# A gated linear attention with its loop operands moved to PSUM, its summing matmuls made narrow and its LayerNorm split between GpSimd and ScalarE

## The chip, the cores and the metric

One core of one Trainium2 chip runs the whole program. Five engines work side by side: TensorE (PE), VectorE (DVE), ScalarE (ACT), GpSimd (POOL) and SyncE (SP), which here only issues DMAs. They wait for each other through semaphores. The metric is the device time of the program in microseconds (us), median of three runs.

## What is computed

The input has 16 sequences of 256 tokens with 256 features, in float32. Four blocks with residual follow each other: a first attention, a feed-forward block, a second attention (the "b" attention), and the feed-forward block again. Only the b attention is changed, and the preparation of its weights, which lies in the first feed-forward block. Its core, for 16 heads with 8 key and 16 value features each:

```python
gk = jax.nn.log_sigmoid(x @ Wgk1 @ Wgk2 + bgk2) / GATE_LOGIT_NORMALIZER
def step(S, inp):
    qt, kt, vt, gt = inp
    S = S * jnp.exp(gt)[..., None] + kt[..., None] * vt[..., None, :]
    ot = jnp.einsum('bhk,bhkv->bhv', qt, S)
    return (S, ot)
g = (x @ Wg).reshape(b, t, h, dv)
o = o * jax.lax.rsqrt(jnp.mean(o * o, axis=-1, keepdims=True) + EPS) * norm_w
o = o * (g * jax.nn.sigmoid(g))
return o.reshape(b, t, vd) @ Wo
```

x is the LayerNorm of the block's input. The recurrence over the 256 tokens is what makes it a scan.

## The kernel before

`attention_b` takes the 16 sequences one after another. A step c of its software pipeline holds the projections of sequence c, the recurrence of sequence c-2, the sum over keys of c-3, the normalising of the output of c-4 and the output projection of c-5. Each engine has its own `step(i, c)`, written by hand; what stands in it is issued in that order, and `need(...)` is a semaphore wait in it. Steps 0 to 6 are written out, then comes a loop of 4 steps per turn, then the rest.

In a step the work goes so. PE transposes the LayerNorm's output xn (L1257), ACT and DVE split it in a high and a low part (xt_hi L1326, xt_lo L1419), and PE projects with three products per weight (hi*hi, hi*lo, lo*hi; L1248) to the gate's low rank (gk), to k and q, to v and to the swish gate g: 42 matmuls of 256 columns. ACT makes the decay of the recurrence: z, its absolute value, Exp, Ln, then after DVE's log_sig (L1427) an Exp into the tile decay (L1345). v goes to DRAM (L1185) and comes back with each value row spread over the 8 keys of its head (L1198, 2 MB into kv). DVE multiplies 12 of the 16 value columns of kv by k (L1439, `DVE_V = 12`), POOL the other 4 (L1225). Then DVE runs the recurrence as 8 scans of 512 elements (L1453: state = decay * state + kv). POOL multiplies the states by q in two halves (L1231, named state<-state,q), and PE sums over the keys with `sum_keys`, one matmul of 128 output columns for each value column (L1302, 16 per step, float32). DVE and ACT normalise (L1469 to L1483), ACT and DVE split the result again (o_hi, o_lo L1432), PE projects it with Wo in 12 products (L1288), and DVE adds the residual (L1463).

The LayerNorm of the next sequence is DVE's bn_stats, a copy of the counts (stats_count, L1403), bn_aggr and an add of epsilon (L1407), POOL's power -0.5 (L1212), and DVE's xn in two instructions (L1413). ACT loads a function table whenever Silu, Exp and Ln follow one another; there are three loads in a step.

## Time and profile before

| what | us |
|---|---|
| median of 3 runs | 2318.7 (2315.51 to 2319.06) |
| the profiled execution | 2317.03, its span 2315.3 |
| first attention and first feed-forward block, to about | 1565 |
| b attention, about 1565 to 2080 | 515 |
| last feed-forward block, about 2080 to 2315 | 235 |

The profile's page gives for the whole span PE busy 87%, DVE 76%, ACT 56% and POOL 12%. That is a mean over blocks with different limits. The blocks are run one after another with a barrier between them, so the b attention has to be read by itself. In its 40 slices of the span, slices 28 to 35 belong to it: PE shows 4 to 6 tenths there, DVE 9, ACT 3 to 5 and POOL 5 to 6, and TensorE's granted clock 7 tenths of full speed against 9 or more elsewhere.

### The profile page before, as it was taken

How to read it: one execution, taken by the hardware profiler on the slowest of the kernel's cores; microseconds unless marked ns; L12 is line 12 of the kernel's file. 1: busy time of each engine (PE TensorE's matmuls, PEld its weight loads, DVE VectorE, ACT ScalarE, POOL GpSimd, SP SyncE). 2: the span in 40 equal slices, each digit the busy share in tenths (PEclk: the TensorE clock that was granted, in tenths of full speed). 3: DMA queues.
4: the chain of work that ended last, by engine and by line, in shares of the span. 5: the costliest groups of instructions: out<-in, count | busy, mean ns of one | idle time of the engine just before them, and what ended most of it. 6: DMA issues, size and time to landing. Idle time of an engine off the chain costs nothing. (4 is left out here: it accounts for less than half of the span.)

```text
span 2315.3 us, 43199 instructions
## 1 busy us (share of the span) xinstructions
PE 2012.8 (87%) x14980; PEld 1820.1 (79%) x14980; DVE 1760.3 (76%) x4466; ACT 1294.7 (56%) x2529; POOL 279.4 (12%) x118
## 2 busy tenths in 40 slices
PE   6999999999999999999999879994566666448998
PEld 5999999999999999999999768883455555446887
DVE  6787778777877877777777655554999999964555
ACT  6777777777777777777777533334344444322332
POOL 0000000000000000000000000002655555410000
PEclk8999999999999999999999999996777777778999
DMA  5000000000000000000000031105534444311111
GB/s 162 2 14 14 0 14 14 14 0 14 14 0 14 14 14 0 14 14 0 14 14 9 6 88 45 36 27 128 123 86 106 108 108 99 93 34 35 37 36 37
DMA packets 65028, 92.29 MB, mean 40 GB/s; under 512 B 9536, under 2 KB 59600, under 8 KB 62928
## 3 DMA queue, kind: packets, MB, share of 16 engines
q1 hardware_dynamic: 64976, 91.62, 14.7%
q8 instruction: 30, 0.49, 0.1%
q14 instruction: 22, 0.18, 0.0%
HBM read 70.63 MB, written 20.97 MB: 40 GB/s over the span
## 5 line engine op out<-in xcount | busy, mean ns | idle before, releaser
L395 ACT COPY a_qk<-a_qk_ps 128x512 f32<-128x512 f32 x256 | 150.4, 588 | 218.1 <-PE a_qk_ps L257 218.1
L532 DVE CUSTOM_DVE_ANT_0 a_at<-a_at_ps,a_at_mask 128x128 f32<-128x128 f32 (+1 forms) x512 | 162.7, 355 | 78.0 <-PE a_at_ps L339 77.6
L1453 DVE TENSOR_TENSOR_SCAN b_state<-b_decay,b_kv 128x512 f32<-128x512 f32 x128 | 212.7, 1730 | 0.3
L339 PE MATMUL a_at_ps<-a_phi 128*128 128x128 f32 (+1 forms) x1024 | 211.0, 329 | 0.0
L980 ACT ACTIVATE f_act_g<-f_gate_ps,f_gate_s 128x512 f32<-128x512 f32 x96 | 65.9, 686 | 247.7 <-PE f_up_ps L931 244.1
L397 ACT ACTIVATE a_ez<-a_qk_ps,a_phi_bn,a_phi_sn 128x512 f32<-128x512 f32 x256 | 201.3, 786 | 0.0
L399 ACT ACTIVATE a_z<-a_qk_ps,a_phi_b,a_phi_s 128x512 f32<-128x512 f32 x256 | 199.5, 779 | 0.0
L257 PE MATMUL a_qk_ps<-a_xt_hi,a_wq_hi 128*128 128x256 f32 x512 | 192.3, 376 | 3.3 <-DVE a_xt_lo L458 3.3
L502 DVE SCALAR_TENSOR_TENSOR a_at<-a_at,a_rden,a_prob 128x128 f32<-128x128 f32 (+1 forms) x512 | 190.6, 414 | 4.0
L1231 POOL TENSOR_TENSOR b_state<-b_state,b_q 128x2048 f32<-128x2048 f32 x32 | 157.1, 4908 | 155.1 <-DVE b_state L1453 155.1
L476 DVE SCALAR_TENSOR_TENSOR a_phi<-a_z,a_ez 128x512 f32<-128x512 f32 x256 | 174.5, 682 | 0.0
L1039 DVE SCALAR_TENSOR_TENSOR f_hid<-f_up_ps,f_up_s,f_act_g 128x512 f32<-128x512 f32 x80 | 60.0, 750 | 149.7 <-ACT f_act_g L980 149.7
L384 ACT CAST a_ot_hi<-a_o_ps 128x256 fp32r<-128x256 f32 x256 | 95.2, 372 | 130.8 <-PE a_o_ps L351 130.8
L405 ACT ACTIVATE a_ez<-a_ez 128x512 f32<-128x512 f32 x256 | 162.5, 635 | 0.0
L308 PE MATMUL a_wo_ps<-a_wo_hi,a_ot_hi 128*128 128x256 f32 x512 | 147.0, 287 | 11.8 <-DVE a_ot_lo L469 10.4
L243 POOL TENSOR_TENSOR a_rstd<-a_var_eps,a_half 128x2 f32<-128x2 f32 x16 | 11.2, 697 | 1183.2 <-DVE a_var_eps L446 1183.2
L351 PE MATMUL a_o_ps<-a_mt,a_v 128*128 128x256 f32 x512 | 153.4, 381 | 0.0
L520 DVE TENSOR_REDUCE a_rmax<-a_sc_ps 128x4 f32<-128x256 f32 x128 | 54.4, 425 | 126.2 <-PE a_sc_ps L320 126.2
L257 PE MATMUL a_v_ps<-a_wv_hi,a_xt_hi 128*128 128x256 f32 x512 | 144.4, 282 | 5.7 <-ACT a_v L410 2.9
L257 PE MATMUL a_v_ps<-a_wv_lo,a_xt_hi 128*128 128x256 f32 x512 | 146.4, 286 | 0.0
L257 PE MATMUL a_qk_ps<-a_xt_lo,a_wk_hi 128*128 128x256 f32 x512 | 144.4, 282 | 0.0
L257 PE MATMUL a_qk_ps<-a_xt_lo,a_wq_hi 128*128 128x256 f32 x512 | 143.9, 281 | 0.0
...
## 6 DMA issues: line engine op xcount, KB each, us to landing
b_kv<-b_values SPq DMA_DIRECT2D x16, 2048.0 KB, 12.8
...
```

Of the source, the lines that this page charges most:

```text
L257: last = nc.tensor.matmul(out, l(k), r(k), start=start and k == 0 and m == 0, stop=k == KT - 1 and m == 2)
L339: last = nc.tensor.matmul(at_ps[:, t * P:P + t * T], phi[:, n % 2, 0, t * P:(t + 1) * P], phi[:, n % 2, 1, 0:(t + 1) * P], start=True, sto ...
L351: nc.tensor.matmul(o_ps[:, 0:T], vn[:, 0], mt[:, n % 2, 0:T], start=False, stop=True, skip_group_check=True).then_inc(o_done, 1)
L395: nc.scalar.copy(qk[:, c % 2], qk_ps[c % 2][:]).then_inc(qk_copied, 1)
L397: nc.scalar.activation(ez[:, c % 2], qk_ps[c % 2][:], ACT.Relu, bias=phi_bn[:, h:h + 1], scale=phi_sn[:, h:h + 1]).then_inc(r_ready, 1)
L399: nc.scalar.activation(z1[:, c % 2], qk_ps[c % 2][:], ACT.Identity, bias=phi_b1[:, h:h + 1], scale=phi_s[:, h:h + 1]).then_inc(z1_ready, 1)
L405: nc.scalar.activation(ez[:, c % 2], ez[:, c % 2], ACT.Exp, scale=-1.0).then_inc(e_ready, 1)
L476: nc.vector.scalar_tensor_tensor(phi[:, n % 2], z1[:, n % 2], PHI_TOP, ez[:, n % 2], ALU.min, ALU.max)\
L502: last = nc.vector.scalar_tensor_tensor(at[:, n % 2, s], at[:, n % 2, s], rden[:, n % 2, t:t + 1], prob[:, n % 2, s], ALU.mult, ALU.add)
L532: last = nc.vector.tensor_tensor_reduce(at[:, n % 2, s], at_ps[:, s], at_mask[:, s], 1.0, 0.0, ALU.mult, ALU.add, den[:, t:t + 1])
L1231: pool.tensor_tensor(state[:, n % 2, vs], state[:, n % 2, vs], q[:, n % 4].unsqueeze(1).broadcast_to([P, DK, T]), ALU.mult)\
L1453: nc.vector.tensor_tensor_scan(state[:, n % 2, m:m + 2].rearrange("p v t -> p (v t)"), decay[:, n % 2].rearrange("p v t -> p (v t)"), kv[: ...
```

## The change

- Every DVE instruction of the loop that had two operands in SBUF gets one in PSUM. decay is a PSUM tile, single instead of double; ACT copies k into half of ms_ps (k_held), and DVE's kv product reads it there; the Ln of the gate goes to PSUM; the gating product reads o_ps directly; the correction of the root is computed in place in ms_ps. To have PSUM for it, v and g share one tile (vg_ps), v copied out before g is projected.
- `DVE_V` is 8 instead of 12: DVE's product has 2048 elements instead of 3072, POOL's 2048 instead of 1024. POOL does it a step earlier, and its two products with q come in two different steps.
- The copy of the counts is gone. The add of epsilon and the negative mean are POOL's, with the power and one product behind it (`power`: 4 instructions of 2 elements), and ACT makes xn. x_ln has 4 buffers.
- `sum_keys` has 32 columns: two matmuls per group of 32 output partitions, four groups, the same 16 matmuls in all. Wq and the others keep their three products; Wo is not split, so the output projection is 4 float32 matmuls instead of 12.
- The weights' preparation follows: 8 loads of Wo's rows and of norm_w instead of 16 each, DVE's masks in step 3 instead of 0 of the first feed-forward block, no split of Wo.

VectorE, from a step's second half on, before (the scans close the step; `x8` is eight of them):

```order
L1483 TENSOR_TENSOR b_on<-b_on,b_swish 128x512
L1419 TENSOR_TENSOR b_xt_lo<-b_xt_ps,b_xt_hi 128x512
L1400 BN_STATS b_stats<-b_x_ln 128x6 x2
L1403 COPY b_stats_count<-b_stats 128x2
L1405 BN_AGGR b_mv<-b_stats 128x2 x2
L1407 TENSOR_SCALAR b_var_eps<-b_mv 128x2
L1427 SCALAR_TENSOR_TENSOR b_log_sig<-b_z,b_z_abs 128x256
L1432 TENSOR_TENSOR b_o_lo<-b_on,b_o_hi 128x512
L1439 TENSOR_TENSOR b_kv<-b_kv,b_k 128x3072
L1413 TENSOR_SCALAR b_xn<-b_x_ln,b_mv,b_rstd 128x256 x2
L1453 SCALAR_TENSOR_TENSOR b_state<-b_decay,b_kv 128x512 x8
L1463 TENSOR_TENSOR b_y<-b_y_ps,b_x_res 128x512
```

VectorE, a whole step of the changed kernel:

```order
L1423 BN_STATS b_stats<-b_x_ln 128x6 x2
L1444 TENSOR_TENSOR b_on<-b_o_ps,b_swish 128x512
L1430 BN_AGGR b_mv<-b_stats 128x2 x2
L1450 SCALAR_TENSOR_TENSOR b_log_sig<-b_z,b_gk_ps 128x256
L1458 TENSOR_TENSOR b_kv<-b_kv,b_ms_ps 128x2048
L1463 SCALAR_TENSOR_TENSOR b_ms_ps<-b_ms_ps,b_rms_sq 128x256
L1466 SCALAR_TENSOR_TENSOR b_ms_ps<-b_ms_ps,b_rms 128x256
L1470 TENSOR_TENSOR b_on<-b_on,b_ms_ps 128x512
L1475 SCALAR_TENSOR_TENSOR b_state<-b_decay,b_kv 128x512 x6
L1434 TENSOR_TENSOR b_xt_lo<-b_xt_ps,b_xt_hi 128x512
L1475 SCALAR_TENSOR_TENSOR b_state<-b_decay,b_kv 128x512 x2
L1499 TENSOR_TENSOR b_y<-b_y_ps,b_x_res 128x512
```

The normalising now stands ahead of the scans, xt_lo two scans before their end, and xn, o_lo and the counts are gone.

TensorE, the end of a step before (the last output product, then the sums, and the next step's gk):

```order
L1288 MATMUL b_y_ps<-b_wo_hi,b_o_lo 128x256
L1302 MATMUL b_o_ps<-b_state,b_sum_keys 128x256 x8
L1257 MATMUL b_xt_ps<-f_ident,b_xn 128x128 x4
L1302 MATMUL b_o_ps<-b_state,b_sum_keys 128x256 x8
L1310 MATMUL b_ms_ps<-b_o_sq,b_mean_vals 128x256 x2
L1248 MATMUL b_gk_ps<-b_xt_hi,b_w_hi 16x256
```

TensorE, the same place of the changed kernel (it begins with the last product of g):

```order
L1257 MATMUL b_vg_ps<-b_xt_hi,b_w_lo 128x256
L1312 MATMUL b_gk_ps<-b_gk 128x256
L43 REGISTER_ALU
L1266 MATMUL b_xt_ps<-f_ident,b_xn 128x128 x4
L43 REGISTER_ALU
L1274 MATMUL b_o_ps<-b_state,b_sum_keys 32x256 x8
L1322 MATMUL b_ms_ps<-b_o_sq,b_mean_vals 128x256 x2
L1257 MATMUL b_kq_ps<-b_xt_hi,b_w_hi 128x256
```

The first half of the sums stands before g's products, behind gk's projection and the output projection; k and q are projected first of all.

The core of the diff; where only new lines stand, the old ones are in the listing above:

```diff
-        self.sum_keys = sb("sum_keys", [P, DK, BH, DK])
+        self.sum_keys = sb("sum_keys", [P, 2, 2 * BH])
 ...
-        DVE_V = 12
+        DVE_V = 8
 ...
-        x_ln = sb("x_ln", [P, TT, D])
+        x_ln = sb("x_ln", [P, 4, TT, D])
 ...
-        decay = sb("decay", [P, 2, 2, T])
 ...
+        xt_ps, kq_ps, vg_ps, gk_ps, decay = (ps(n, [P, 2, T]) for n in ("xt_ps", "kq_ps", "vg_ps", "gk_ps", "decay"))
 ...
+                    if b >= 4:
+                        sp.wait_ge(xn_ready, b - 3)
+                    sp.dma_start(x_ln[:, b % 4], tiles(x_in, b)).then_inc(xln_loaded[b % 4], 16)
 ...
+                load_ln(c + 4)
 ...
+            def power(i, k, par):
+                need(pool, ln_mv, i, TT * TURN, TT * k)
+                pool.tensor_tensor(var_eps[:], mv[:, :, 1], ln_eps[:], ALU.add).then_inc(ln_var, 1)
+                pool.tensor_tensor(mean_neg[:], mv[:, :, 0], minus[:], ALU.mult).then_inc(ln_var, 1)
+                need(pool, ln_var, i, 2 * TURN, 2 * k)
+                need(pool, xn_ready, i, TURN, k - 4)
+                pool.tensor_tensor(rstd[:, par], var_eps[:], half[:], ALU.pow).then_inc(ln_rstd, 1)
+                need(pool, ln_rstd, i, TURN, k)
+                pool.tensor_tensor(shift[:, par], mean_neg[:], rstd[:, par], ALU.mult).then_inc(ln_shift, 1)
 ...
+                if live(i, c - 3):
+                    query(i, c - 3, 1)
+                if live(i, c + 2):
+                    power(i, c + 3, (c + 2) % 4)
+                n = c - 1
 ...
+                if live(i, c - 2):
+                    query(i, c - 2, 0)
 ...
+            def sum_over_keys(i, n, a):
+                need(pe, qs_ready, i, 2 * TURN, 2 * n + a + 1)
+                for j in range(2):
+                    for g in range(4):
+                        last = nc.tensor.matmul(o_ps[32 * g:32 * (g + 1), a], bw.sum_keys[:, j],
+                                                state[:, n % 2, a * DK + 2 * g + j], start=j == 0, stop=j == 1)
+                return last
 ...
+                    project(kq_ps[:, 0], CK)
+                    project(kq_ps[:, 1], CQ).then_inc(kq_done, 1)
                     need(pe, swish_ready, i, TURN, c)
                     for a in range(VH):
+                        last = project(vg_ps[:, a], CV + a * P)
+                    last.then_inc(v_done, 1)
+                    need(pe, ls_ready, i, TURN, c)
+                    project(gk_ps[0:LR, 0], CR, LR).then_inc(gk1_done, 1)
+                n = c - 5
+                if live(i, n):
+                    need(pe, og_ready, i, TURN, n + 1)
+                    need(pe, y_ready, i, TURN, n)
+                    for t in range(TT):
+                        for a in range(VH):
+                            last = nc.tensor.matmul(y_ps[:, t], on[:, n % 2, a, t * P:(t + 1) * P], bw.wo[:, a],
+                                                    start=a == 0, stop=a == VH - 1)
+                    last.then_inc(y_done, 1)
+                n = c - 3
+                if live(i, n):
+                    need(pe, on_ready, i, TURN, n)
+                    sum_over_keys(i, n, 0)
+                if live(i, c):
+                    need(pe, v_ready, i, TURN, c + 1)
+                    for a in range(VH):
+                        last = project(vg_ps[:, a], CG + a * P)
                     last.then_inc(g_done, 1)
                     need(pe, gk1_ready, i, TURN, c + 1)
                     nc.tensor.matmul(gk_ps[:, 1], bw.gk2[:], gk1[:], start=True, stop=True).then_inc(gk2_done, 1)
 ...
+                if live(i, c + 1):
+                    transpose_xn(i, c + 2)
+                if live(i, n):
+                    sum_over_keys(i, n, 1).then_inc(o_done, 1)
                     need(pe, sq_ready, i, TURN, n + 1)
+                    need(pe, og_ready, i, TURN, n)
+                    need(pe, kv_ready, i, TURN, n + 2 if live(i, n + 1) else n + 1)
                     for a in range(VH):
 ...
+            def normalise(i, k, par):
+                need(act, ln_shift, i, TURN, k)
+                need(act, xt_done, i, TURN, k - 1)
+                for t in range(TT):
+                    last = nc.scalar.activation(xn[:, t], x_ln[:, par, t], ACT.Identity, bias=shift[:, par, t:t + 1],
+                                                scale=rstd[:, par, t:t + 1])
+                last.then_inc(xn_ready, 1)
 ...
                 if live(i, c - 1):
                     need(act, g_done, i, TURN, c)
+                    need(act, on_ready, i, TURN, c - 4)
+                    nc.scalar.activation(swish[:, (c - 1) % 4], vg_ps[:], ACT.Silu).then_inc(swish_ready, 1)
                 n = c - 4
                 if live(i, n):
+                    need(act, ms_done, i, TURN, n + 1)
+                    need(act, rms0_ready, i, TURN, n)
+                    nc.scalar.activation(ln_ms[:], ms_ps[:, 0], ACT.Ln, bias=eps[:]).then_inc(ln_ms_ready, 1)
+                if live(i, c - 1):
+                    need(act, e_ready, i, TURN, c)
+                    nc.scalar.activation(gk_ps[:, 1], z_exp[:], ACT.Ln, bias=one[:]).then_inc(ln_ready, 1)
+                if live(i, n):
                     need(act, ln_ms_ready, i, TURN, n + 1)
+                    need(act, og_ready, i, TURN, n)
                     nc.scalar.activation(rms0[:], ln_ms[:], ACT.Exp, scale=-0.5).then_inc(rms0_ready, 1)
+                    need(act, rms0_ready, i, TURN, n + 1)
+                    nc.scalar.activation(rms_sq[:], rms0[:], ACT.Square).then_inc(rms_sq_ready, 1)
+                if live(i, c - 2):
+                    need(act, ls_ready, i, TURN, c - 1)
                     need(act, state_ready, i, DV * TURN, DV * (c - 2))
+                    nc.scalar.activation(decay[:, :, 1:T],
+                                         log_sig[:, c % 2, 1:T].unsqueeze(1).broadcast_to([P, 2, T - 1]), ACT.Exp,
+                                         scale=1.0 / GATE_NORM).then_inc(decay_ready, 1)
 ...
                     need(act, v_done, i, TURN, c + 1)
                     need(act, v_stored, i, 16 * TURN, 16 * c)
+                    nc.scalar.copy(v[:], vg_ps[:]).then_inc(v_ready, 1)
+                if live(i, c + 1):
+                    normalise(i, c + 2, (c + 1) % 4)
+                if live(i, c):
+                    need(act, gk1_done, i, TURN, c + 1)
+                    nc.scalar.copy(gk1[:], gk_ps[0:LR, 0]).then_inc(gk1_ready, 1)
+                    need(act, gk2_done, i, TURN, c + 1)
+                    need(act, ls_ready, i, TURN, c - 1)
+                    nc.scalar.activation(z[:, c % 2], gk_ps[:, 1], ACT.Identity, bias=bw.bgk2[:])
+                    need(act, ln_ready, i, TURN, c)
+                    nc.scalar.activation(z_exp[:], gk_ps[:, 1], ACT.Abs, bias=bw.bgk2[:]).then_inc(abs_ready, 1)
+                    need(act, abs_ready, i, TURN, c + 1)
+                    nc.scalar.activation(z_exp[:], z_exp[:], ACT.Exp, scale=-1.0).then_inc(e_ready, 1)
+                if live(i, c + 1):
                     split_xt(i, c + 2)
 ...
                     need(act, o_done, i, TURN, n + 1)
+                    need(act, ms_done, i, TURN, n)
                     nc.scalar.activation(o_sq[:], o_ps[:], ACT.Square).then_inc(sq_ready, 1)
+                n = c - 1
+                if live(i, n):
+                    need(act, kv_ready, i, TURN, n)
+                    need(act, ms_done, i, TURN, c - 2 if live(i, c - 3) else 0)
                     need(act, og_ready, i, TURN, c - 3)
+                    nc.scalar.copy(ms_ps[:, 1], k_[:, n % 4]).then_inc(k_held, 1)
 ...
+                need(dve, ln_shift, i, TURN, k - 1)
 ...
+                if live(i, c + 2):
+                    statistics(i, c + 3, (c + 2) % 4)
+                n = c - 4
+                if live(i, n):
+                    need(dve, sq_ready, i, TURN, n + 1)
+                    need(dve, swish_ready, i, TURN, n + 1)
+                    need(dve, y_done, i, TURN, n - 1)
+                    nc.vector.tensor_tensor(on[:, n % 2], o_ps[:], swish[:, n % 4], ALU.mult).then_inc(on_ready, 1)
+                if live(i, c + 2):
+                    aggregate()
 ...
+                    need(dve, decay_ready, i, TURN, c - 2)
+                    nc.vector.scalar_tensor_tensor(log_sig[:, (c - 1) % 2], z[:, (c - 1) % 2], 0.0, gk_ps[:, 1],
+                                                   ALU.min, ALU.subtract).then_inc(ls_ready, 1)
 ...
+                    need(dve, k_held, i, TURN, n + 1)
+                    need(dve, ln_ms_ready, i, TURN, n - 1)
+                    nc.vector.tensor_tensor(first, first, ms_ps[:, 1].unsqueeze(1).broadcast_to([P, DVE_V, T]),
+                n = c - 4
+                if live(i, n):
+                    need(dve, rms_sq_ready, i, TURN, n + 1)
+                    nc.vector.scalar_tensor_tensor(ms_ps[:, 0], ms_ps[:, 0], B_EPS, rms_sq[:], ALU.add, ALU.mult)\
+                      .then_inc(err_ready, 1)
+                    need(dve, err_ready, i, TURN, n + 1)
+                    nc.vector.scalar_tensor_tensor(ms_ps[:, 0], ms_ps[:, 0], 3.0, rms0[:], ALU.subtract, ALU.mult)\
+                      .then_inc(rms_ready, 1)
+                    need(dve, rms_ready, i, TURN, n + 1)
+                    need(dve, on_ready, i, TURN, n + 1)
+                    nc.vector.tensor_tensor(on[:, n % 2], on[:, n % 2],
+                                            ms_ps[:, 0].unsqueeze(1).broadcast_to([P, VH, T]), ALU.mult)\
+                      .then_inc(og_ready, 1)
 ...
+                                                 decay[:].rearrange("p v t -> p (v t)"),
 ...
+                    need(dve, kv_ready_pool, i, TURN, n + 1)
+                    for m in range(0, DV - 4, 2):
+                        scan(n, m)
+                if live(i, c + 1):
+                    split_xt(i, c + 2)
+                if live(i, n):
+                    for m in range(DV - 4, DV, 2):
+                        scan(n, m)
```

## Rows read from the trace of the kernel before

**Rows 1.** Stage table, steady steps: us; busy us of each engine; PEclk, DMA share, GB/s.

```profile
1689.00:1951.00 262.00, 159.72 (x859) 137.28 (x859) 260.09 (x234) 104.05 (x179) 146.01 (x36) 0.79 0.44 108
```

**Rows 2.** VectorE's timeline, one step: start us, us, engine, line, operation, xcount.

```profile
1789.18 0.66 DVE L1463 TENSOR_TENSOR b_y<-b_y_ps,b_x_res 128x512 f32<-128x512 f32 x1
1789.76 4.35 DVE L1469 TENSOR_TENSOR b_rms_sq<-b_rms 128x256 f32<-128x256 f32 x1
...
1798.55 0.68 DVE L1432 TENSOR_TENSOR b_o_lo<-b_on,b_o_hi 128x512 fp32r<-128x512 f32 x1
1799.15 3.35 DVE L1439 TENSOR_TENSOR b_kv<-b_kv,b_k 128x3072 f32<-128x3072 f32 x1
1802.42 2.80 DVE L1413 TENSOR_SCALAR b_xn<-b_x_ln,b_mv,b_rstd 128x256 f32<-128x256 f32 x2
1805.15 13.30 DVE L1453 TENSOR_TENSOR_SCAN b_state<-b_decay,b_kv 128x512 f32<-128x512 f32 x8
1818.37 0.66 DVE L1463 TENSOR_TENSOR b_y<-b_y_ps,b_x_res 128x512 f32<-128x512 f32 x1
```

**Rows 3.** GpSimd's timeline, from the same step and from an early one.

```profile
1789.34 4.50 POOL L1231 TENSOR_TENSOR b_state<-b_state,b_q 128x2048 f32<-128x2048 f32 x1 [3.40 <-DVE b_state L1453]
1799.16 5.59 POOL L1225 TENSOR_TENSOR b_kv<-b_kv,b_k 128x1024 f32<-128x1024 f32 x1
...
1623.87 4.55 POOL L1231 TENSOR_TENSOR b_state<-b_state,b_q 128x2048 f32<-128x2048 f32 x1 [3.39 <-DVE b_state L1453]
```

**Rows 4.** VectorE's timeline beside the last of those.

```profile
1624.30 0.74 DVE L1400 BATCH_NORM_STATS2 b_stats<-b_x_ln 128x6 f32<-128x256 f32 x2
1625.07 3.38 DVE L1403 COPY b_stats_count<-b_stats 128x2 f32<-128x2 f32 x1
```

**Rows 5.** Single lines of the program: duration ns min/median/max, first and last start us.

```profile
L1453 DVE TENSOR_TENSOR_SCAN b_state<-b_decay,b_kv x128: 1187/1194/5474, 1610.5 to 2045.3; 128x512 f32<-128x512 f32 x128
L1469 DVE TENSOR_TENSOR b_rms_sq<-b_rms x16: 394/4349/4352, 1672.7 to 2071.5; 128x256 f32<-128x256 f32 x16
L1413 DVE TENSOR_SCALAR b_xn<-b_x_ln,b_mv,b_rstd x32: 399/408/2495, 1573.1 to 1950.9; 128x256 f32<-128x256 f32 x32
L1231 POOL TENSOR_TENSOR b_state<-b_state,b_q x32: 4492/4926/5350, 1615.2 to 2046.6; 128x2048 f32<-128x2048 f32 x32
L1212 POOL TENSOR_TENSOR b_rstd<-b_var_eps,b_half x16: 695/812/929, 1572.4 to 1944.4; 128x2 f32<-128x2 f32 x16
```

**Rows 6.** TensorE's timeline: a half of the sums; then products of the first attention.

```profile
1807.04 3.62 PE L1302 MATMUL b_o_ps<-b_state,b_sum_keys 128*128 128x256 f32 x16
...
703.47 0.28 PE L308 MATMUL a_wo_ps<-a_wo_hi,a_ot_lo 128*128 128x256 f32 x1
703.68 0.45 PE L320 MATMUL a_sc_ps<-a_qk 128*64 128x64 f32 x8
...
704.45 0.82 PE L339 MATMUL a_at_ps<-a_phi 128*128 128x128 f32 x4
```

**Rows 7.** Stage table by 3 us: TensorE idle, and 6 us after it began again (1797.14).

```profile
1788.00:1791.00 3.00, 0.00 (x0) 0.00 (x0) 3.00 (x4) 0.00 (x0) 1.66 (x1) 0.75 0.08 27
...
1803.00:1806.00 3.00, 3.00 (x22) 2.53 (x22) 3.00 (x3) 1.09 (x5) 1.75 (x1) 0.97 0.00 0
```

**Rows 8.** ScalarE's timeline: Silu, and the table load behind it.

```profile
1771.13 0.60 ACT L1336 ACTIVATE b_swish<-b_g_ps 128x512 f32<-128x512 f32 x1
1771.74 1.28 ACT L1341 ACT_TABLE_LOAD   x1
```

**Rows 9.** The line that spreads v (L1198): DMA from issue to landing.

```profile
DMA to landing us min/median/max: 11.9/12.8/13.4
```

**Rows 10.** VectorE's timeline: first scans, last scans, last output.

```profile
1610.52 13.27 DVE L1453 TENSOR_TENSOR_SCAN b_state<-b_decay,b_kv 128x512 f32<-128x512 f32 x8
...
2033.19 13.30 DVE L1453 TENSOR_TENSOR_SCAN b_state<-b_decay,b_kv 128x512 f32<-128x512 f32 x8
...
2078.66 0.69 DVE L1463 TENSOR_TENSOR b_y<-b_y_ps,b_x_res 128x512 f32<-128x512 f32 x1 [3.02 <-PE b_y_ps L1288]
```

321 lines of the change are left out of this document (101 added, 220 removed).

## Prediction

> **What bounds the kernel now.** I read first the page's slices, to see that only the b attention differs from its surroundings, then the stage table of its steady steps, then the timeline of VectorE over one step, then GpSimd's beside it, and last the single instructions at their shortest, median and longest. In the steady steps VectorE is busy 260.1 of 262 us, TensorE 160, GpSimd 146, ScalarE 104 [rows 1]. So a step is as long as VectorE's instructions: from one y to the next 1818.37 - 1789.18 = 29.2 us [rows 2]. But three of its instructions are longer than they need be. The square of rms0 takes 4.35 us and has a shortest case of 0.39: GpSimd's product with q runs from 1789.34 to 1793.84, and the square starts at 1789.76 and ends with it [rows 2, 3, 5]. The pair of xn takes 2.80 instead of some 0.75, while GpSimd's kv product ends at 1804.75 [rows 2, 3, 5]. The eight scans take 13.2 instead of 8 x 1.17 = 9.4; the longest scan is 5.47 [rows 2, 5]. Together 4.0 + 2.0 + 3.8 = 9.8 us in a step are waits that count as busy. What is not held up: y, with one operand in PSUM, lasts 0.66 though GpSimd starts within it [rows 2, 3], and bn_stats, with one operand in SBUF and a tiny output, starts inside GpSimd's 4.55 and lasts its 0.74, while the copy of two counts behind it waits 3.38 [rows 3, 4]. So the trace separates the kinds: two SBUF operands, or a plain SBUF to SBUF copy or scale, wait for GpSimd's long products; one SBUF operand does not.
>
> **VectorE's step after.** All loop instructions but bn_stats and bn_aggr have a PSUM operand, so the 9.8 go. bn_aggr is not shown beside a GpSimd product; it moves to a place where one runs, and at worst would wait as the copy did, 3.4 us; I take 0, as it is of bn_stats' kind. Removed are the square (0.43 from start to start), o_lo (0.60, [rows 2]), xn (0.75), the counts and the add of epsilon (some 0.2), and 1024 of 3072 elements of the kv product (3.35 / 3072 x 1024 = 1.1): 3.0 in all. The remaining ones are replaced one for one. 29.2 - 9.8 - 3.0 = **16.4 us**. No scan with its decay in PSUM is shown. The bounds are nothing extra, as for y's 0.66 for 512 elements against 0.68 for o_lo [rows 2], and a gain of nothing at all from PSUM, which is a rival below. I take nothing extra.
>
> **GpSimd's step after.** Three products of 2048 elements at their shortest, 4.49 [rows 5]: 13.5. (The kv product lasted 5.59 for 1024 elements only because it stood beside VectorE's 3.35 [rows 2, 3].) The power costs 0.70 to 0.81 [rows 5]; the three other instructions of 2 elements have no row, at least some 0.3, at most the power's 0.81, so 1.6 to 3.2 for the four. I take 2.7: **16.2 us**, between 15.1 and 16.7. None of this was on the path before; now it is as long as VectorE's.
>
> **The chain through TensorE.** The change makes a ring that one step closes. DVE's log_sig frees gk_ps, for TensorE to project gk; behind that on its queue stand the output projection, half the sums, g, gk2, the transposes and the other half; ScalarE squares o; TensorE makes the mean square; ScalarE copies k, computes Silu, both Ln, and then log_sig can run. Its terms: 256 columns of float32 are (3.62 - 0.16) / 16 = 0.216 an instruction, the 0.16 being what a burst's end lies behind its last start (0.28 for a product whose like start 0.12 apart, [rows 6]). So gk 6 x 0.12 = 0.7, output projection 8 x 0.216 = 1.7, g 12 x 0.12 = 1.4, gk2 0.4, transposes 0.5, end 0.2. The sums are 16 + 16 instructions, 3.46 per half if nothing overlaps. Now four of them in a row go to different 32 columns of the array. The nearest row is the scores of the first attention, 8 instructions of 64 columns, alternating between two halves of the array: 0.45 - 0.16 = 0.29 us, where 8 x 0.054 = 0.43 would be their time one by one, 1.5 times as fast [rows 6]. For four groups I take 1.8 times: 1.9 per half. The bounds are 3.46 (no overlap) and 0.9 (all four at once). Into and out of such a block costs 0.1 each time: the last product of 703.47 would be followed at 703.59, and the block starts at 703.68 [rows 6]; four times 0.1 = 0.4. The Trainium skill (TensorEngine Tiling, Theoretical Speedup and Key Properties) gives up to 4 times for 32 columns, and says that changing the tiling mode drains the engine; an estimate by its 4 would make the ring 2 us shorter and leave the step to VectorE, and by its rule on the drain the trace agrees with 0.1 us, which is small. TensorE's part is then 0.7 + 1.7 + 1.9 + 1.4 + 0.4 + 0.5 + 1.9 + 0.2 + 0.4 = 9.1. ScalarE's part: Square 0.6, mean square 1.1, copy 0.4, two table loads 2.6 and Silu 0.6 [rows 8], two Ln 1.0, VectorE's log_sig 0.4: 6.7. With ten handovers of 0.05 the ring is **16.3 us** at full clock.
>
> ScalarE alone is no bound: 104 / 262 x 29.2 = 11.6 us a step [rows 1], and it gives up three instructions (o, o_hi, ms) for four (xn twice, the square of rms0, the copy of k). The spread of v takes 12.8 us [rows 9], under a step, and it is needed only in the next one by GpSimd; that is 3 us or so of room. The waits that the change adds on SP's queue (the store of y now behind the spread) come with VectorE's y, which nobody but the next x_res waits for. The edits in the first feed-forward block are a few instructions of under 1 us on engines that TensorE hides there: 0, at most 3 us either way.
>
> **The sum.** Three rings of 16.4, 16.2 and 16.3 that hand work to each other don't run at exactly the largest; I take 16.7 a step, bounds 16.2 and 17.5. From first to last scans 2033.19 - 1610.52 = 422.7 us lie in 15 steps [rows 10]; after 15 x 16.7 = 250.5: -172.2. The last scans lose their stall: -3.9. From their end (2046.4) to the last y's end (2079.4) it takes 32.9 us [rows 10]. After, what stands there is GpSimd's 4.5, sums 2, Square and mean square 1.7, loads and Ln, Exp and square 3.8, three VectorE instructions 1.6, projection 1.9 and y 0.7, 16.2 at full clock, and I add 3 since TensorE will not be at it: 19, so -13.9. The first scans begin earlier, since v no longer stands behind gk's products nor its copy behind an Exp table load, and only GpSimd's 4.5 follows the spread, not VectorE's 3.35 + 2.8: -6.6, between -3 and -10. Sum -196.6. The profiled execution took 2317.0; 2317.0 - 196.6 = 2120.4. The median of the runs is 1.7 above it: **2122 us**.
>
> **Rivals.**
> 1. *The narrow sums don't overlap.* The ring is 16.3 + 2 x 1.55 = 19.4 us, and VectorE idles 3 us a step, waiting in log_sig. 15 x 2.7 = 40: 2162. For it: the scores show only 1.5 times, on two halves. Against: they show that.
> 2. *TensorE's clock falls in the new gaps.* Before, it is granted 0.75 and then half of 2.4 GHz after TensorE stopped at 1786.5, and 0.97 again only 6 us after it began at 1797.14 [rows 7]. After, the gaps are short: some 2 us ahead of log_sig, under 1 elsewhere. If it ran half the ring at 1.2 GHz, 9.1 becomes 13.6 and a step 20.9: + 63, 2185.
> 3. *The transfer of v decides.* Stores and spreads nearer to each other could stretch what took 12.8; then GpSimd waits. A step of 18 us: + 20, 2142.
> 4. *PSUM does not free the scans* (the change does not do what it says). GpSimd's three products still stop VectorE for as long as now: 16.4 + 9.8 = 26.2, 15 x 9.5 = 143 more: 2265. Against it: y and bn_stats in rows 2 to 4.
> 5. *Slower than before.* If TensorE stays at 1.2 GHz and the sums don't overlap, its part of the ring is 2 x (9.1 + 3.1) = 24.4 and the ring 31.6 with the mean square doubled too: + 15 x 14.9 = 224, 2345. It is slower from a ring of some 29.8 us on, as the fill and the tail are gained anyhow. Against it: an engine that is busy 24 of 31 us was given full clock back in this trace after 6 us [rows 7].
>
> **How the numbers follow.** Forecast (period 16.2 to 17.5, 2110 to 2134) 0.58; rival 1 0.16; rival 2 0.10; rival 3 0.08; rival 4 0.05; rival 5 0.03. The range goes from 2107, the least of period, fill and tail, to 2170, which takes in rivals 1 and 3: 0.82. About 0.2% is what a measurement of this kernel can tell from no change; faster by more 0.96, within 0.01, slower 0.03.
>
> **What would show it.** In the profile after: scans at 1.17 to 1.19 us all through, with no 5 us case; no instruction of VectorE that ends with a GpSimd one; GpSimd's products at 4.5; VectorE busy over 95% and GpSimd over 90% of the steady steps; TensorE's granted clock near 1.00 there; 16 instructions of 32 columns in about 2.1 us. The prediction is wrong if the scans still stretch (rival 4), if 16 such instructions take 3.6 and VectorE waits for ScalarE's Ln ahead of log_sig (rival 1, or 2 if the clock is below 0.9), or if GpSimd's kv product waits for the spread (rival 3).

## The result, and the profile after

| | median us (lowest to highest) | ratio to before, 95% interval |
|---|---|---|
| before | 2317.1 (2314.6 to 2319.1) | |
| after | 2103.6 (2103.0 to 2104.2) | 0.908 [0.9065, 0.9094] |
| forecast | 2122 (range 2107 to 2170) | |

Faster, as forecast, by 213.5 us instead of 196.6, so much that the time lies 3 us below the low end of the range. The question is which terms of the sum were too small.

Stage table of the steady steps (us; busy us of PE, PEld, DVE, ACT, POOL; PEclk, DMA share, GB/s), to be read against [rows 1]:

```profile
1650.00:1810.00 160.00, 126.38 (x929) 95.08 (x930) 156.50 (x194) 118.11 (x217) 152.19 (x68) 0.94 0.80 194
```

VectorE is busy 98% and GpSimd 95%, where [rows 1] had 99 and 56. Both engines are now busy at once; before, VectorE's 99% held waits that counted as busy. One step on VectorE's timeline (start us, us, engine, line, operation), against [rows 2]:

```profile
1711.83 0.66 DVE L1499 TENSOR_TENSOR b_y<-b_y_ps,b_x_res 128x512 f32<-128x512 f32 x1
1712.41 0.74 DVE L1423 BATCH_NORM_STATS2 b_stats<-b_x_ln 128x6 f32<-128x256 f32 x2
1713.44 0.69 DVE L1444 TENSOR_TENSOR b_on<-b_o_ps,b_swish 128x512 f32<-128x512 f32 x1 [0.29 <-DVE b_stats L1423]
...
1714.20 0.39 DVE L1450 SCALAR_TENSOR_TENSOR b_log_sig<-b_z,b_gk_ps 128x256 f32<-128x256 f32 x1
1714.51 2.28 DVE L1458 TENSOR_TENSOR b_kv<-b_kv,b_ms_ps 128x2048 f32<-128x2048 f32 x1
...
1718.24 6.79 DVE L1475 TENSOR_TENSOR_SCAN b_state<-b_decay,b_kv 128x512 f32<-128x512 f32 x6
...
1725.53 2.32 DVE L1475 TENSOR_TENSOR_SCAN b_state<-b_decay,b_kv 128x512 f32<-128x512 f32 x2
1727.77 0.66 DVE L1499 TENSOR_TENSOR b_y<-b_y_ps,b_x_res 128x512 f32<-128x512 f32 x1
```

From y to y it is 15.94 us. The only gap is 0.29 us, a wait for its own bn_stats. GpSimd beside it, against [rows 3]:

```profile
1707.48 9.08 POOL L1225 TENSOR_TENSOR b_state<-b_state,b_q 128x2048 f32<-128x2048 f32 x2
1716.52 0.20 POOL L1213 TENSOR_TENSOR b_var_eps<-b_mv,b_ln_eps 128x2 f32<-128x2 f32 x1
...
1716.94 0.70 POOL L1217 TENSOR_TENSOR b_rstd<-b_var_eps,b_half 128x2 f32<-128x2 f32 x1
...
1717.87 4.56 POOL L1238 TENSOR_TENSOR b_kv<-b_kv,b_k 128x2048 f32<-128x2048 f32 x1
```

Its four small instructions take 1717.87 - 1716.52 = 1.35 us, its three products 4.5 each, so 15.0 a step. It starts the loop behind VectorE and runs without a gap for seven steps of 14.9 to 15.0 us; from about 1720 us on it has caught up and waits 0.9 us a step for VectorE's scans. And the scans one by one (min/median/max ns), against 1187/1194/5474 in [rows 5]:

```profile
L1475 DVE TENSOR_TENSOR_SCAN b_state<-b_decay,b_kv x128: 1193/1195/1223, 1608.9 to 1847.8; 128x512 f32<-128x512 f32 x128
```

TensorE, against [rows 6]: it waits for VectorE's log_sig, and a half of the narrow sums takes 1.00 us from its start to the next matmul's. Behind it is ScalarE's second Ln of the step, whose result log_sig reads:

```profile
1714.64 0.29 PE L1257 MATMUL b_gk_ps<-b_xt_hi,b_w_hi 128*16 128x256 f32 x1 [1.82 <-DVE b_log_sig L1450]
...
1717.18 1.07 PE L1274 MATMUL b_o_ps<-b_state,b_sum_keys 128*32 128x256 f32 x16
1718.18 0.38 PE L1257 MATMUL b_vg_ps<-b_xt_hi,b_w_hi 128*128 128x256 f32 x1
```

```profile
1712.08 0.47 ACT L1361 ACTIVATE b_gk_ps<-b_z_exp,b_one 128x256 f32<-128x256 f32 x1
```

Ln is done at 1712.55 and log_sig starts at 1714.20: the ring through TensorE and ScalarE has 1.65 us of room in a step, so it is 14.3 us long and not 16.3.

Where the time of the profiled execution went (span 2315.3 before, 2102.0 after):

| stretch | forecast | measured |
|---|---|---|
| to the first scans (1610.5; 1608.9) | -6.6 | -1.6 |
| first to last scans, 15 intervals (422.7; 231.1) | -172.2 | -191.6 |
| last scans, to the next instruction's start (13.2; 8.9) | -3.9 | -4.3 |
| their end to the last y's end (32.9; 19.0) | -13.9 | -13.9 |
| behind it (235.9; 234.0) | 0 | -1.9 |
| sum | -196.6 | -213.3 |

The rows of after for it, VectorE's timeline (before's are [rows 10]):

```profile
1608.91 6.79 DVE L1475 TENSOR_TENSOR_SCAN b_state<-b_decay,b_kv 128x512 f32<-128x512 f32 x6
...
1622.05 6.79 DVE L1475 TENSOR_TENSOR_SCAN b_state<-b_decay,b_kv 128x512 f32<-128x512 f32 x6
...
1840.02 9.01 DVE L1475 TENSOR_TENSOR_SCAN b_state<-b_decay,b_kv 128x512 f32<-128x512 f32 x8
...
1867.30 0.69 DVE L1499 TENSOR_TENSOR b_y<-b_y_ps,b_x_res 128x512 f32<-128x512 f32 x1 [3.94 <-PE b_y_ps L1297]
```

The 15 intervals between scans are 13.1, 16.6, 15.8, eight of 15.9 to 16.0, then 14.8, 14.8, 14.5, 13.9: the first lacks y and the normalising, the last four have no bn_stats and the last two no xt_lo. The 16.6 is without y too, but in it and in the next step VectorE waits 1.34 and 0.58 us for ScalarE's Ln ahead of log_sig:

```profile
1634.53 0.42 DVE L1450 SCALAR_TENSOR_TENSOR b_log_sig<-b_z,b_gk_ps 128x256 f32<-128x256 f32 x1 [1.34 <-ACT b_gk_ps L1361]
...
1650.32 0.42 DVE L1450 SCALAR_TENSOR_TENSOR b_log_sig<-b_z,b_gk_ps 128x256 f32<-128x256 f32 x1 [0.58 <-ACT b_gk_ps L1361]
```

### The profile page after: what moved, and what is told of

It reads as the page before. It is cut to its first block and busy times, and to the rows that moved or that the text cites. A ratio compares the mean times of both kernels' runs of the same rounds, so it can differ in the third digit from the quotient of the medians.

```text
span 2102.0 us, 43060 instructions
## 1 busy us (share of the span) xinstructions
PE 1934.7 (92%) x14916; PEld 1729.6 (82%) x14916; DVE 1545.8 (74%) x4366; ACT 1295.8 (62%) x2544; POOL 268.6 (13%) x167
## 3 DMA queue, kind: packets, MB, share of 16 engines
q1 hardware_dynamic: 64976, 91.62, 16.4%
## 5 line engine op out<-in xcount | busy, mean ns | idle before, releaser
L243 POOL TENSOR_TENSOR a_rstd<-a_var_eps,a_half 128x2 f32<-128x2 f32 x16 | 11.2, 699 | 1182.6 <-DVE a_var_eps L446 1182.6
L1225 POOL TENSOR_TENSOR b_state<-b_state,b_q 128x2048 f32<-128x2048 f32 x32 | 145.4, 4559 | 12.1 <-DVE b_state L1475 12.1
L1475 DVE TENSOR_TENSOR_SCAN b_state<-b_decay,b_kv 128x512 f32<-128x512 f32 x128 | 145.5, 1199 | 0.2
```

What stands on the lines that cost most here:

```text
L1475: nc.vector.tensor_tensor_scan(state[:, n % 2, m:m + 2].rearrange("p v t -> p (v t)"), decay[:].rearrange("p v t -> p (v t)"), kv[:, n % 4 ...
```

## Experiments

The theory: the gain is VectorE's freedom from GpSimd's products, the step is then VectorE's own instruction stream, and every addition to it costs its full length; TensorE's ring has 1.65 us of room, GpSimd 0.9. The rivals: less work or better balance made the gain, or another engine already sets the step. Ten kernels are the changed kernel with one or two edits, one is the kernel before with one part of the change. Times are medians; the ratio is to the kernel before on the same chip. No run takes back the move of xn to ScalarE or the unsplit Wo by itself: what these two are worth is only read from their rows of before.

### The decay in SBUF again

```diff
-        xt_ps, kq_ps, vg_ps, gk_ps, decay = (ps(n, [P, 2, T]) for n in ("xt_ps", "kq_ps", "vg_ps", "gk_ps", "decay"))
+        xt_ps, kq_ps, vg_ps, gk_ps = (ps(n, [P, 2, T]) for n in ("xt_ps", "kq_ps", "vg_ps", "gk_ps"))
+        decay = sb("decay", [P, 2, T])
```

> The changed kernel with one edit: the decay tile, read by the eight scans of a step, is in SBUF again instead of PSUM. Everything else (single tile, order, 8 value columns each for VectorE and GpSimd) stays. Theory A, two SBUF operands wait for GpSimd's long products and a PSUM operand frees an instruction of that: scans and GpSimd's three products of 4.55 us exclude each other, so a step is at least 9.0 + 13.6 = 22.6 us instead of 15.96, with switches 23 to 25; 15 steps of + 7.5 are + 113, some 2215 us (2195 to 2265), and the profile shows scans of up to 5 us. Theory B, the gain came from less work and better balance, and PSUM has no part in it: 2104, or 2110 if a scan with two SBUF operands starts every 1.17 instead of every 1.117 us.

Measured: 2229.9 us, 0.9625 [0.961, 0.9639], 126 us over the changed kernel. VectorE, then GpSimd, one step:

```profile
1727.14 15.15 DVE L1476 TENSOR_TENSOR_SCAN b_state<-b_decay,b_kv 128x512 f32<-128x512 f32 x6
...
1742.79 2.32 DVE L1476 TENSOR_TENSOR_SCAN b_state<-b_decay,b_kv 128x512 f32<-128x512 f32 x2
...
1751.44 15.12 DVE L1476 TENSOR_TENSOR_SCAN b_state<-b_decay,b_kv 128x512 f32<-128x512 f32 x6
```

```profile
1726.80 4.57 POOL L1239 TENSOR_TENSOR b_kv<-b_kv,b_k 128x2048 f32<-128x2048 f32 x1
1735.87 5.33 POOL L1226 TENSOR_TENSOR b_state<-b_state,b_q 128x2048 f32<-128x2048 f32 x1 [4.50 <-DVE b_state L1476]
```

Six scans take 15.15 instead of 6.79 us, 8.4 us of waiting or 4.2 for each of the two products of GpSimd that they meet (the longest scan of this run lasts 5.50), and the step is 24.3 us. The wait goes both ways: GpSimd's product of 1735.87, begun while a scan runs, takes 5.33 instead of 4.55. Theory A. The two that nothing blocks take 2.32 us, as in the changed kernel: PSUM makes a scan neither faster nor slower, it only takes it out of GpSimd's way.

### k for VectorE's kv product from SBUF

```diff
-                    nc.vector.tensor_tensor(first, first, ms_ps[:, 1].unsqueeze(1).broadcast_to([P, DVE_V, T]),
+                    nc.vector.tensor_tensor(first, first, k_[:, n % 4].unsqueeze(1).broadcast_to([P, DVE_V, T]),
```

> The changed kernel with one edit: VectorE's product of kv with k reads k from SBUF, so both its operands are in SBUF (ScalarE still makes the copy in PSUM). In the changed kernel's trace it starts at 1714.51 us, 2 us before the end of a GpSimd product (1716.5), and GpSimd's own next product starts 1.1 us after that. Theory A, two SBUF operands exclude GpSimd: 2.0 to 4.5 us a step of waiting or of GpSimd held up, 2103.6 + 15 x 2.0 to 15 x 4.5, 2134 to 2170 us. Theory B, only the scans are sensitive: 2104.

Measured: 2128.7 us, 0.9177 [0.9161, 0.9193]: 25 more, less than expected. VectorE, then GpSimd:

```profile
1739.64 3.20 DVE L1458 TENSOR_TENSOR b_kv<-b_kv,b_k 128x2048 f32<-128x2048 f32 x1
```

```profile
1731.61 4.52 POOL L1238 TENSOR_TENSOR b_kv<-b_kv,b_k 128x2048 f32<-128x2048 f32 x1
1736.09 11.16 POOL L1225 TENSOR_TENSOR b_state<-b_state,b_q 128x2048 f32<-128x2048 f32 x2
...
1748.66 4.53 POOL L1238 TENSOR_TENSOR b_kv<-b_kv,b_k 128x2048 f32<-128x2048 f32 x1
```

VectorE's product waits 0.9 us for GpSimd, and GpSimd's next one waits for it: its pair takes 11.16 instead of 9.08. GpSimd's step is 1748.66 - 1731.61 = 17.05 us, never waiting for VectorE's data, and it is now the bound. Theory A in its mechanism; of 2.0 to 4.5 us a step 1.0 to 1.1 showed, since the phase had moved, and what was held up was GpSimd, which had 0.9 us to give. That is only some 8 of the 25 us: about 11 lie in the last four steps, where both kv products meet and GpSimd's lasts up to 6.6 us and VectorE's up to 6.0.

### The copy of the counts back

```diff
                 need(dve, ln_shift, i, TURN, k - 1)
+                nc.vector.tensor_copy(stats_count[:], stats[:, :, 0])
```

> The changed kernel with one addition: VectorE's copy of the two statistics counts, SBUF to SBUF, is back between bn_stats and the gating product. In the changed kernel's trace that place is at 1713.2 us, and a GpSimd product runs from 1712.0 to 1716.5. Theory A, the copy waits for the end of GpSimd's product: 3.3 us a step in the 13 or 14 steps with statistics, 2104 + 44 = 2148 us (2135 to 2167). Theory B, the phases of the two engines shift until the copy falls between two products, or so small a copy does not wait: 0.2 us a step, 2107.

Measured: 2134.6 us, 0.9213 [0.9199, 0.9227]. VectorE, then GpSimd:

```profile
1748.17 3.27 DVE L1428 COPY b_stats_count<-b_stats 128x2 f32<-128x2 f32 x1
```

```profile
1746.88 4.53 POOL L1226 TENSOR_TENSOR b_state<-b_state,b_q 128x2048 f32<-128x2048 f32 x1 [0.71 <-DVE b_state L1477]
```

Two elements for 3.27 us: the copy ends where GpSimd's product does. 3.0 us a step, as theory A said (the 0.29 of own wait lies in it), and 31 instead of 44 us in all, since only the steady steps pay in full. In the kernel before, this copy took 0.17 us in the steady steps, where GpSimd was idle at that place, and waited only in the first ones (3.38 us, [rows 4]). So most of the 31 us that its removal is worth come from the rest of the change, which filled GpSimd.

### The small LayerNorm sums back on VectorE

```diff
+                need(dve, ln_mv, i, TT * TURN, TT * k)
+                nc.vector.tensor_scalar(var_eps[:], mv[:, :, 1], LN_EPS, None, ALU.add).then_inc(ln_var, 1)
+                nc.vector.tensor_scalar(mean_neg[:], mv[:, :, 0], -1.0, None, ALU.mult).then_inc(ln_var, 1)
...
-                need(pool, ln_mv, i, TT * TURN, TT * k)
-                pool.tensor_tensor(var_eps[:], mv[:, :, 1], ln_eps[:], ALU.add).then_inc(ln_var, 1)
-                pool.tensor_tensor(mean_neg[:], mv[:, :, 0], minus[:], ALU.mult).then_inc(ln_var, 1)
```

> The changed kernel with one edit: the add of epsilon and the negative mean (2 elements each) are VectorE's again, two tensor_scalar from SBUF to SBUF behind bn_aggr, and no longer GpSimd's. In the changed kernel's trace they would be ready at 1714.5 us while a GpSimd product runs to 1716.5. Theory A, they wait for its end like the copy of the counts, whose run showed 3.28 us each time: 2.0 + 0.3 of own wait + 0.2 = 2.5 us a step, 14 steps, 2138 us (2120 to 2150). Theory B, they cost VectorE only their 0.5 us: 2110, and GpSimd wins 0.3 us a step that it does not need.

Measured: 2128.9 us, 0.9187 [0.9171, 0.9202]. VectorE:

```profile
1744.76 2.14 DVE L1429 TENSOR_SCALAR b_var_eps<-b_mv 128x2 f32<-128x2 f32 x1
1746.81 0.16 DVE L1430 TENSOR_SCALAR b_mean_neg<-b_mv 128x2 f32<-128x2 f32 x1
```

Theory A, 25 us, the steady step 18.3: the first waits until GpSimd's product ends, the second costs its 0.16. One tensor operand is enough for that: SBUF to SBUF with a constant. bn_aggr, 0.24 for two beside the same product, does not wait. A scale and a copy do.

### Eight value columns each, in the kernel before

```diff
-        DVE_V = 12
+        DVE_V = 8
```

> The kernel before with one part of the change alone: 8 value columns of the kv product for VectorE and 8 for GpSimd. All its operands are in SBUF. Theory A, the two products exclude each other there, so moving columns to GpSimd takes nothing off the sum: VectorE's 3.35 and GpSimd's 2.24 behind it become 2.28 and 4.5, 1.2 us more a step, 2316 + 15 x 1.2 = 2334 us. Theory B, the engines work side by side and the better balance is a gain by itself: 1.07 less a step, 2300 us.

Measured: 2336.1 us, 1.0077 [1.0057, 1.0097], 0.8% slower, little but outside the interval. GpSimd, then VectorE:

```profile
1810.39 6.71 POOL L1225 TENSOR_TENSOR b_kv<-b_kv,b_k 128x2048 f32<-128x2048 f32 x1
```

```profile
1812.59 5.00 DVE L1413 TENSOR_SCALAR b_xn<-b_x_ln,b_mv,b_rstd 128x256 f32<-128x256 f32 x2
```

GpSimd's 6.71 stand against 5.59 for half the work in [rows 3]: VectorE's 2.29 and 4.4 of its own, one behind the other. VectorE's own product is 1.06 us shorter, but xn behind it waits for GpSimd's and takes 5.00 instead of 2.80, so the step is 30.3 instead of 29.2 us. Theory A. The balance by itself costs 18 us; it is a gain only with the PSUM operands.

### Twelve and four, in the changed kernel

```diff
-        DVE_V = 8
+        DVE_V = 12
```

> The changed kernel with one edit: 12 value columns of the kv product for VectorE and 4 for GpSimd, as before the change. Theory A, the step is VectorE's stream: the product takes 3.35 instead of 2.28 us, 1.07 a step for 15 steps and as much ahead of the first scans at most, 2103.6 + 16 = 2119.7 us (2117 to 2121), and GpSimd idles 3.3 us a step. Theory B, GpSimd's relief of 2.2 us a step gives some of it back, since VectorE's scans are waited for less: 2104 to 2112.

Measured: 2118.3 us, 0.914 [0.9126, 0.9154], 14.7 more; the steady step is 17.0 to 17.1. Each of VectorE's 1.07 us is paid; GpSimd's relief gives nothing. Theory A. Read with the run before it: the same four columns given to GpSimd cost 18 us in the kernel before and gain 15 in the changed one.

### Wide sums

```diff
-                for j in range(2):
-                    for g in range(4):
-                        last = nc.tensor.matmul(o_ps[32 * g:32 * (g + 1), a], bw.sum_keys[:, j],
-                                                state[:, n % 2, a * DK + 2 * g + j], start=j == 0, stop=j == 1)
+                for m in range(DK):
+                    last = nc.tensor.matmul(o_ps[:, a], bw.sum_keys[:, m], state[:, n % 2, a * DK + m],
+                                            start=m == 0, stop=m == DK - 1)
```

> The changed kernel with one edit: the sums over keys with masks of 128 columns (16 matmuls a step as before the change) instead of 32 columns in four groups. In the changed kernel's trace a half of the narrow sums takes 1.0 us, in the kernel before a half of the wide ones 3.46: 4.9 us more TensorE work in a step. Theory A, TensorE and ScalarE form a ring that has some 1.65 us of room before VectorE's log_sig is late: the step becomes 16.0 + 4.9 - 1.65 = 19.2 us and VectorE idles 3 us ahead of log_sig; 12 to 15 such steps give 2140 to 2152 us. Theory B, TensorE's three waits of a step (1.8, 0.8 and 1.7 us) all give way: 4.3 of 4.9 are hidden, + 0.6 a step, 2112.

Measured: 2146.5 us, 0.9268 [0.9253, 0.9282]. TensorE, then VectorE:

```profile
1732.19 3.62 PE L1273 MATMUL b_o_ps<-b_state,b_sum_keys 128*128 128x256 f32 x16
```

```profile
1729.27 0.42 DVE L1449 SCALAR_TENSOR_TENSOR b_log_sig<-b_z,b_gk_ps 128x256 f32<-128x256 f32 x1 [2.91 <-ACT b_gk_ps L1360]
...
1748.46 0.42 DVE L1449 SCALAR_TENSOR_TENSOR b_log_sig<-b_z,b_gk_ps 128x256 f32<-128x256 f32 x1 [3.05 <-ACT b_gk_ps L1360]
```

The steps take 19.0 us, once 19.2, with VectorE idle ahead of log_sig. Theory A, which said 19.2. The first half takes 3.27 us to the start of the same product of g that followed after 1.00, and the second, to the mean square, is 2.5 us longer: 4.7 us and not the 4.9 expected, and 14.3 + 4.7 = 19.0. The narrow sums are worth 43 us, and 1.65 us of their saving per step is not used.

### The order of the narrow sums

```diff
-                for j in range(2):
-                    for g in range(4):
+                for g in range(4):
+                    for j in range(2):
```

> The changed kernel with one edit: the narrow sums in another order, both matmuls of one group of 32 output partitions one behind the other before the next group, instead of the four groups in turn. In the changed kernel a half (16 instructions of 32 columns) takes 1.0 us from its start to the next matmul's, where 128-column ones took 3.46. Theory A, the four-fold speed comes from neighbours in different groups: now only the last of each group overlaps with the first of the next, a half takes 2 to 3 us, the ring through TensorE has 1.65 us of room (the run with wide sums cost 3.0 us a step for 4.9 us more work): 2 x 1 to 2 x 2 more is 0.3 to 2.3 us a step, 2108 to 2136 us. Theory B, the order does not matter: 1.0 us a half, 2104.

Measured: 2102.2 us, 0.9071 [0.9056, 0.9086], the changed kernel's time. TensorE:

```profile
1731.36 1.09 PE L1274 MATMUL b_o_ps<-b_state,b_sum_keys 128*32 128x256 f32 x16
```

Theory B: the order of the groups makes no difference here, 16 instructions still take 1.0 us to the next matmul. Why neighbours in the same group cost nothing is not shown.

### The wait for bn_stats moved

```diff
+            def stats_done(i, k):
                 need(dve, ln_stats, i, TT * TURN, TT * k)
                 need(dve, ln_shift, i, TURN, k - 1)
...
-                    aggregate()
+                    stats_done(i, c + 3)
                 if live(i, c - 1):
...
+                if live(i, c + 2):
+                    aggregate()
```

> The changed kernel with one edit: VectorE's wait for its own bn_stats stands ahead of log_sig instead of ahead of the gating product, and bn_aggr behind log_sig. The 0.29 us in which VectorE idles ahead of the gating product go. Theory A, the steady step is VectorE's instruction stream alone: 13 steps are 0.29 shorter, some 2100 us (2098.5 to 2101). Theory B, the step is already GpSimd's or the ring's through TensorE: no change, 2103.6.

Measured: 2099.6 us, 0.9064 [0.9052, 0.9077]. VectorE:

```profile
1711.90 0.74 DVE L1423 BATCH_NORM_STATS2 b_stats<-b_x_ln 128x6 f32<-128x256 f32 x2
1712.57 0.67 DVE L1445 TENSOR_TENSOR b_on<-b_o_ps,b_swish 128x512 f32<-128x512 f32 x1
1713.15 0.41 DVE L1451 SCALAR_TENSOR_TENSOR b_log_sig<-b_z,b_gk_ps 128x256 f32<-128x256 f32 x1
```

The gap is gone, and the step is 15.55 us, 0.39 shorter where 0.29 was expected; 4 us in all. The step was VectorE's. The intervals of the two ratios overlap; it is the timeline that tells them apart. It has the lowest median of the kernels here.

### The same, and seven value columns for VectorE

```diff
-        DVE_V = 8
+        DVE_V = 7
```

> The changed kernel with two edits: VectorE's wait for bn_stats moved as in the run d_wait_moved (15.55 us a step, 2099.6 us), and 7 instead of 8 value columns of the kv product for VectorE, 9 for GpSimd. VectorE's step is 0.28 shorter, 15.27; GpSimd's is 15.0 (3 x 4.55 + 1.36) + 0.57 = 15.6, and it idled 0.4 before its first product of a step. Theory A, GpSimd becomes the bound: 15.6 to 16.0 us a step, 2100 to 2106. Theory B, VectorE is still the bound: 15.27, 2099.6 - 12 x 0.28 = 2096.

Measured: 2101.7 us, 0.9069 [0.9054, 0.9084]. VectorE, then GpSimd:

```profile
1636.03 0.42 DVE L1451 SCALAR_TENSOR_TENSOR b_log_sig<-b_z,b_gk_ps 128x256 f32<-128x256 f32 x1 [2.87 <-ACT b_gk_ps L1361]
...
1734.06 6.79 DVE L1478 TENSOR_TENSOR_SCAN b_state<-b_decay,b_kv 128x512 f32<-128x512 f32 x6
...
1749.35 6.79 DVE L1478 TENSOR_TENSOR_SCAN b_state<-b_decay,b_kv 128x512 f32<-128x512 f32 x6
```

```profile
1736.61 0.19 POOL L1213 TENSOR_TENSOR b_var_eps<-b_mv,b_ln_eps 128x2 f32<-128x2 f32 x1
...
1752.18 0.19 POOL L1213 TENSOR_TENSOR b_var_eps<-b_mv,b_ln_eps 128x2 f32<-128x2 f32 x1
```

Neither theory alone. VectorE's steady step is 15.29 (B), GpSimd's 15.4 to 15.6 (15.57 in the one shown), so GpSimd slips some 0.2 us behind in each and has not stopped VectorE by the end of the loop. What VectorE wins there is lost early, where log_sig waits 2.9 us twice for ScalarE's Ln (1.5 and 0.8 in the run with eight columns and the same wait moved); TensorE's sums had waited 1.9 to 2.0 us for GpSimd's products there, which are longer. Seven and eight columns give the same within the noise.

### The first scans earlier

```diff
+                if isinstance(i, int) and i == 0 and c == 2:
+                    first_decay()
                 if live(i, c - 1):
                     need(act, g_done, i, TURN, c)
...
                     for m in range(0, DV - 4, 2):
+                        if late and m == 4:
+                            gate()
                         scan(n, m)
```

Here first_decay is the Exp of the first decay, gate is VectorE's log_sig, and late means step 2.

> The changed kernel with one edit in step 2, where the first recurrence runs (the steps of the loop stay as they are): ScalarE makes the first decay ahead of the Silu, and VectorE does the first kv product ahead of log_sig, which stands behind the first two scans. In the changed kernel's trace the first scans start at 1608.91 us though GpSimd's part of kv is done at 1603.80: log_sig waits for ScalarE until 1606.20, and the decay is done at 1608.08 only. So the first scans come to some 1606.1 us, 2.8 earlier. Theory A, that fill is bounded by more than one chain: GpSimd's second kv product waits for the spread of v until 1613.38 whatever happens, its two products with q follow until 1627.0, and the third scans (1638.60) stand behind a log_sig that waits for ScalarE: the gain is lost again by the third scans, 2103 to 2104 us. Theory B, VectorE's stream is all that counts from the first scans on: 2103.6 - 2.4 = 2101.2 us.

Measured: 2103.7 us, 0.9075 [0.9063, 0.9087], no change. VectorE:

```profile
1607.18 2.34 DVE L1486 TENSOR_TENSOR_SCAN b_state<-b_decay,b_kv 128x512 f32<-128x512 f32 x2
...
1615.90 0.69 DVE L1441 TENSOR_TENSOR b_xt_lo<-b_xt_ps,b_xt_hi 128x512 fp32r<-128x512 f32 x1 [1.59 <-ACT b_xt_hi L1347]
...
1635.72 0.42 DVE L1457 SCALAR_TENSOR_TENSOR b_log_sig<-b_z,b_gk_ps 128x256 f32<-128x256 f32 x1 [1.99 <-ACT b_gk_ps L1368]
```

This execution runs 1.15 us later up to GpSimd's first product (1600.43 instead of 1599.28). Against that the first scans are 2.9 us earlier, the second (1622.58) 0.6, the third (1639.79) not at all. Theory A: in the fill a gain on one chain is taken back by the next.

## Why the prediction was wrong, step by step

**Right.** The mechanism, and most of its size. The decay in SBUF brings a 24.3 us step and the 5 us scans back, so rival 4 is out. y, kv, on, xt_lo are what the rows of before said; the tail came to 19.0 us as summed, in part by luck: the 3 us added for a slower TensorE were a guess, and the last projection at half clock (3.8 instead of 1.9), longer sums (2.9 instead of 2) and a wait of 0.7 for the y tile happened to add up to it, less 0.9 on ScalarE. GpSimd's products take 4.5. VectorE sets the step. No rival came: v's spread lands in time in the steady steps (GpSimd's kv product follows its small instructions without a gap), and TensorE is granted 0.94.

**The step that failed is the period of 16.7 us, multiplied by 15.** The stretch from first to last scans took 231.1 us and was forecast at 250.5, so 19.4 us lie there. Points 1, 2 and 4 make up the sum (some 6.7, 4.5 and 8.2 us); point 3 is the reason behind point 2.

1. VectorE's 16.4 should have been 15.95. "The eight scans take 13.2 instead of 8 x 1.17 = 9.4": the 1.17 was near a single scan's duration, while the next one starts 1.12 after it. [Rows 5] and [rows 2] held it: 13.30 - 5.47 = 7.83 is seven starts, 1.12 each. Unblocked, eight scans are 9.0; the stall was 4.3 and not 3.8. That corrects 16.4 to 15.9. That the step then came so near to it is in part luck: the wait of 0.29 for bn_stats, which the sum did not have, was offset by some 0.2 us of smaller savings.
2. "Three rings ... don't run at exactly the largest; I take 16.7": 0.3 for coupling, and it was 0. Only VectorE was that long. GpSimd's step was 15.0, its four small instructions 1.35 instead of the 2.7 taken and under even the lower bound of 1.6; and TensorE's 14.3. With about 1 us of room or more on both, nothing couples in the steady steps. Early on something does: ahead of the two waits of log_sig shown above (1.34 and 0.58), TensorE's sums had waited 0.64, 0.63 and 1.66 us for GpSimd's products. Those 1.9 us are within point 4. 1 and 2 together are 0.75 x 15 = 11.2 us.
3. The sums' halves, 1.9 taken and 1.00 measured, were the reason why the ring seemed as long as VectorE. I had drawn the 1.8 times from a row on two groups [rows 6]; four groups of 32 columns gave 3.46 / 1.00 = 3.5 times (3.3 by the 3.27 of the run with wide sums). The Trainium skill (TensorEngine Tiling (Array Packing), Theoretical Speedup) says up to 4, and the estimate by it, a ring 2 us shorter that leaves the step to VectorE, is what happened: 14.3 instead of 16.3.
4. Fifteen equal steps. The first and the last four are shorter (the second a little longer), 8.2 us in all against 15 x 15.95 = 239.3. The kernel before shows the same (422.7 for 15 steps of 29.2, which would be 438), so a measured total with short steps was set against a computed one without. A like slip is in the expectation of the counts' run, 44 for 31, which charged every step in full.

**The other way** went the fill, by 5 us. "Only GpSimd's 4.5 follows the spread": the block began 1.7 us later (the first feed-forward block was allowed 0 to 3), and what follows the spread is a different chain. VectorE, then ScalarE, of the changed kernel:

```profile
1606.20 0.42 DVE L1450 SCALAR_TENSOR_TENSOR b_log_sig<-b_z,b_gk_ps 128x256 f32<-128x256 f32 x1 [2.35 <-ACT b_gk_ps L1361]
1606.54 2.28 DVE L1458 TENSOR_TENSOR b_kv<-b_kv,b_ms_ps 128x2048 f32<-128x2048 f32 x1
```

```profile
1606.19 1.28 ACT L1371 ACT_TABLE_LOAD   x1
1607.48 0.60 ACT L1371 ACTIVATE b_decay<-b_log_sig 128x510 f32<-128x510 f32 x1
```

GpSimd is done at 1603.8, but VectorE's kv product stands behind a log_sig that waits for ScalarE, and ScalarE loads three tables from 1602.5 to 1607.5. The sum: 19.4 - 5.0 + 0.4 for the last scans + 1.9 behind the block = 16.7 us more gain than forecast. Of the 1.9 I have no cause.

**Rival 2** deserves a word, as its condition occurred and its price did not. TensorE's clock fell in the steady steps (us, busy us of each engine, PEclk, DMA share, GB/s):

```profile
1715.00:1718.00 3.00, 3.00 (x29) 2.05 (x26) 2.93 (x4) 2.49 (x7) 2.84 (x6) 1.00 0.87 301
1726.00:1729.00 3.00, 3.00 (x16) 3.00 (x16) 3.00 (x5) 2.95 (x5) 2.49 (x2) 0.50 0.86 180
```

In the second stretch TensorE, after waits of 1.8, 0.8 and 1.8 us in the step before, is at half of 2.4 GHz. The step that holds it lasts 16.02 us instead of 15.94, but the 0.08 are a longer wait of VectorE for its own bn_stats (0.38 instead of 0.29), and two other steps with such a fall (at 1678 to 1682 and 1774 to 1777) last 15.94. In the run with that wait moved, every steady step is 15.54 to 15.56, with and without a fall. So these falls cost nothing; the room of 1.65 us in the ring took them.

**Rival 5**'s ring of 31.6 us does not hold the doubled mean square that it names; with it, it is 32.7. Nothing else hangs on it.

**The range.** Its low end stood on a period of at least 16.2, and the measured 15.95 lies under it. The scans' 1.17 had been taken as known and got no bound of its own, and short steps had none either. With a period of 16.2 and the short steps the low end would have been some 8 us lower.
